# A decoder of six sublayers on one core: the end of a LayerNorm in the attention loop moves from GpSimd to VectorE

## The chip, the cores and the metric

The kernel runs on one core of one Trainium2 chip. The metric is the device time of one execution in microseconds (us). A time that two runs share to within about 0.2% can't be told from no change.

## What is computed

Two decoder layers on x of 8 batches x 100 rows x 512 features, everything in float32. Each layer has a mixing step, a cross-attention to a context of 722 rows per batch, and a feed-forward network. Behind each of these six stands a residual sum and a LayerNorm without weights:

```
def _layernorm(x, axis=-1, eps=1e-05):
    m = jnp.mean(x, axis=axis, keepdims=True)
    v = jnp.var(x, axis=axis, keepdims=True)
    return (x - m) / jnp.sqrt(v + eps)
...
    x = _layernorm(x + _L0_xattn_ref(x, ctx_1024, ...), axis=-1)
...
    x = _layernorm(x + _L1_xattn_ref(x, ctx_1024, mask_BxS2_ik0, ...), axis=-1)
```

The change concerns the LayerNorms behind the two cross-attentions, which have 16 heads of 32 features each.

## The kernel before

Every engine runs a list of instructions of its own, written out by hand, and semaphores order the engines among each other. Each float32 operand of a matmul is split into a high and a low part, and three matmuls (helper `three`, L310 to L312) stand for one product; much of the work of ScalarE (ACT), VectorE (DVE) and GpSimd (POOL) is to make these parts.

The cross-attention of a layer goes over 8 batches b. The first and the last are written out; the six between them are a loop, whose semaphore values are computed from b. In a batch there are 8 steps t = 0 to 7 of two heads each (2t and 2t + 1). The work is staggered: step t computes the scores of heads 2t + 2 and 2t + 3 (`scores`, L1572), from which VectorE takes the row maxima (`head_max`, L1139, and `max_parts`, L1154 and L1156). These are turned by TensorE (`max_turned`, L1580) and set as rows by ScalarE (`max_rows`, L802). Step t also computes the transposed scores of heads 2t and 2t + 1 (`scores_turned`, L1601), of which ScalarE takes the exponentials (L772 and L775 for the even head, L785 and L790 for the odd one). The low parts of the even head come from VectorE (`low_parts`, L1145), those of the odd head from GpSimd (`odd_probs_lo`, L513; in step 4 VectorE makes them too). TensorE multiplies by the values one step later (`weighted`, L1615).

Beside this the context of batch b + 1 is split, in four chunks c = 0 to 3 of 128 x 722: the high parts on ScalarE (`context_hi`, L730), the low parts on GpSimd (`context_lo`, L506), chunk 0 in step 2, chunk 1 in step 3, chunks 2 and 3 in step 4. On ScalarE chunk 3 comes behind the exponentials of head 9 and behind `max_rows` for step 5. In step 5 TensorE begins the keys of batch b + 1 (`keys`), and waits there for all four chunks. The last batch of a layer has no context to split.

The LayerNorm of batch b - 1 lies in batch b. In step 0 VectorE adds the residual into `y` (L1188) and takes mean and variance (`norm_stats`, L1086 and L1088). In step 1 GpSimd takes the inverse root (`root`, L538 and L540), and then `norm_apply` of GpSimd (L542) computes (y - mean) * rstd in two instructions: L545 subtracts and writes `y` back, and L548 multiplies into `x_res`. In step 2 GpSimd adds the bias of the output projection to the rows of batch b (`add_bias`, L555). The normalised rows of batch b - 1 are read again when the layer's last batch is done; the next residual sum in `y` waits for `ln_x`, which the last instruction of the LayerNorm raises. Batch 0 of a layer has no LayerNorm before it, and that of batch 7 is applied behind the loop by VectorE. So GpSimd's `norm_apply` runs 7 times a layer, 14 times in all.

VectorE has a function of the same name (L1090), one instruction (L1093): a tensor_scalar of 100 x 512 that subtracts `mv` and multiplies by `rstd`, two operands with one value a row. The other LayerNorms of the kernel use it.

The order on VectorE in a step of a middle batch is: `head_max(2t + 2)`, `heads_out(t - 2)` (L1161), `head_max(2t + 3)`, `max_parts(t + 1)`, `low_parts(2t)`, and the low parts of keys (L1108 or L1111) in steps 0, 1, 2, 5, 6 and 7.

Of the kernel before, what the change touches and what calls it, by code (L numbers as in the profile page):

```python
# [6 lines left out]
NB, T, D = 8, 100, 512  # L7
# [69 lines left out]
def decoder_kernel(nc, d):  # L77
    fp32, f32r, i32 = mybir.dt.float32, mybir.dt.float32r, mybir.dt.int32
    ACT, ALU, AX = mybir.ActivationFunctionType, mybir.AluOpType, mybir.AxisListType
# [3 lines left out]
    def at(name, shape, dt):  # L83

        n = 4
        for x in shape[1:]:
            n *= x
        t = nc.alloc_sbuf_tensor_at(name, shape, dt, offset=top[0])
        top[0] += -(-n // 32) * 32
        assert top[0] <= LIMIT, (name, top[0], LIMIT)  # L90
        return t
# [6 lines left out]
    with ctx:  # L98
        def sem(name):
            return ctx.enter_context(nc.semaphore(name))  # L100
# [3 lines left out]
        x_res = at("x_res", [T, NB, D], fp32)  # L104
# [3 lines left out]
        y = at("y", [T, 2, D], fp32)  # L108
        stats = at("stats", [T, 2, 6], fp32)
        mv = at("mv", [T, 2, 2], fp32)  # L110
        veps = at("veps", [T, 2, 1], fp32)
        rstd = at("rstd", [T, 2, 1], fp32)
# [135 lines left out]
        ln_eps, ln_rstd, ln_x = sem("ln_eps"), sem("ln_rstd"), sem("ln_x")  # L248
# [5 lines left out]
        def sems(prefix, names):  # L254

            return namedtuple("Sems", names)(*[sem(prefix + n) for n in names.split()])

        A = sems("att_", "ctx_in0 ctx_in1 more_in ctx_hi ctx_even ctx_odd k_mm k_hi k_lo kd_out0 kd_out1 ks_in0 ks_in1 ks_in2 ks_in3 v_mm v_hi v_lo "
                         "q_mm q_hi q_lo q_out0 q_out1 qs_in0 qs_in1 qs_in2 qs_in3 s_mm maxed nm_hi nm t_mm rows_set st_mm exped pt_hi lo_even lo_odd pv_mm "
                         "u_done sums r_done z_done x_done o_sum o_scaled o_biased o_hi o_lo resid_done mask_in mask_done shift "  # L260
                         "mask_out pads")
        F = sems("ffn0_", "p_mm p_hi p_lo h_mm h_act h_hi h_lo acc_mm q_hi q_lo")
        R = sems("ret_", "tables_in q_mm q_raw rot_mm cos sin rope zero kb_hi k_ready x_ready q_hi q_ready v_mm v_hi "
# [5 lines left out]
        def wait(eng, s, v):  # L269

            if isinstance(v, int) and v <= 0:
                return
            eng.wait_ge(s, v)

        def wait_apart(eng, s, v):

            wait(eng, s, v)
            if not isinstance(v, int):
                eng.sem_inc(apart, 1)  # L280
# [215 lines left out]
        def _(pool):  # L496
# [12 lines left out]
            def odd_probs_lo(L, b, t):  # L509

                h = 2 * t + 1
                wait_apart(pool, A.pt_hi, H * (b + NB * L) + h + 1)
                nc.gpsimd.tensor_tensor(pT[:, h % 4, :, T:2 * T], p[:, t % 2, :].rearrange("p (k t) -> p k t", k=NKC),  # L513
                                        pT[:, h % 4, :, 0:T], ALU.subtract).then_inc(A.lo_odd, 1)
# [24 lines left out]
                wait_apart(pool, ln_eps, n + 1)  # L539
                nc.gpsimd.tensor_tensor(rstd[:, s, :], veps[:, s, :], mhalf[0:T, 0:1], ALU.pow).then_inc(ln_rstd, 1)  # L540

            def norm_apply(L, n, b):  # L542

                wait_apart(pool, ln_rstd, n + 1)
                nc.gpsimd.tensor_tensor(y[:, 0, :], y[:, 0, :], mv[:, 0, 0:1].to_broadcast([T, D]), ALU.subtract)\  # L545
                  .then_inc(A.shift, 1)
                wait_apart(pool, A.shift, b + (NB - 1) * L + 1)
                nc.gpsimd.tensor_tensor(x_res[:, b, :], y[:, 0, :], rstd[:, 0, :].to_broadcast([T, D]), ALU.mult)\  # L548
                  .then_inc(ln_x, 1)

            def add_bias(L, b, s, n, done):

                wait_apart(pool, ln_y, n - (0 if s is None else 1))
                s = s or 0
                nc.gpsimd.tensor_tensor(resid[:, s, :], x_res[:, b, :], rows[:, :], ALU.add).then_inc(done, 1)  # L555
# [5 lines left out]
            def attention(L, base):  # L561
                def batch(b, last, first=False):
                    for t in range(PAIRS):
                        if t != 4:
                            odd_probs_lo(L, b, t)
                        if t == 1 and not first:
                            root(base + b - 1, 0)
                            norm_apply(L, base + b - 1, b - 1)
                        if t == 2:
                            add_bias(L, b, None, base + b, A.resid_done)  # L570
                        if t in CONTEXT_AT and not last:
                            for c in CONTEXT_AT[t]:
                                context_lo(L, b + 1, c)
                        if L == 0 and last and t >= 3:
                            split_ffn0(t - 3)
                    if L == 0 and last:
                        pool.wait_ge(w_split, BLOCKS["u2"] + 2)
                    low_values(L, b)

                pool.wait_ge(rows_in, 16 + 32 * L)  # L580
                batch(0, False, first=True)
                with nc.gpsimd.Fori(1, NB - 1) as b:
                    batch(b, False)
                batch(NB - 1, True)
                root(base + NB - 1, 0)
                if L == 0:
                    split_ffn0(5)
# [488 lines left out]
        def _(dve):  # L1076
# [13 lines left out]
            def norm_apply(n, s, src, b):  # L1090

                dve.wait_ge(ln_rstd, n + 1)
                nc.vector.tensor_scalar(x_res[:, b, :], src,  # L1093
                                        mv[:, s, 0:1], rstd[:, s, :], ALU.subtract, ALU.mult).then_inc(ln_x, 1)
# [41 lines left out]
            def attention(L, base):  # L1136
# [5 lines left out]
                def low_parts(b, h):  # L1142

                    dve.wait_ge(A.exped, H * (b + NB * L) + h + 1)
                    nc.vector.tensor_tensor(pT[:, h % 4, :, T:2 * T].rearrange("p (i k) t -> p i k t", i=2),  # L1145
                                            st_view[h % 2].rearrange("p i (k t) -> p i k t", k=HK),
                                            pT[:, h % 4, :, 0:T].rearrange("p (i k) t -> p i k t", i=2), ALU.subtract)\
                      .then_inc((A.lo_even, A.lo_odd)[h % 2], 1)
# [9 lines left out]
                def heads_out(b, t):  # L1158

                    dve.wait_ge(A.pv_mm, PAIRS * (b + NB * L) + t + 1)  # L1160
                    nc.vector.tensor_reduce(heads_sum[:, 2 * t:2 * t + 2, :],  # L1161
                                            psO[0:STACK, 0:4 * T].rearrange("p (e x t) -> p e t x", e=2, x=2), AX.X,
                                            ALU.add).then_inc(A.u_done, 1)
# [27 lines left out]
                def batch(b, last, first=False):  # L1191
                    B = b + NB * L
                    for t in range(PAIRS):
                        if t < PAIRS - 1:
                            head_max(b, 2 * t + 2)
                        if t >= 2:
                            heads_out(b, t - 2)
                        if t == 0 and not first:
                            add_residual(b - 1)
                        if t < PAIRS - 1:  # L1200
                            head_max(b, 2 * t + 3)
                            max_parts(b, t + 1)
                        low_parts(b, 2 * t)
                        if t in KEYS_AT:
                            keys_lo(L, b, *KEYS_AT[t])
                        if t in NEXT_KEYS_AT and not last:
                            keys_lo(L, b + 1, *NEXT_KEYS_AT[t])
                        if t == 0 and not first:
                            norm_stats(base + b - 1, 0, y[:, 0, :])
                        if t == 4:  # L1210
                            low_parts(b, 2 * t + 1)
                    heads_out(b, PAIRS - 2)
                    heads_out(b, PAIRS - 1)
                    if not last:
                        values_lo(L, b + 1, 0)
                        values_lo(L, b + 1, 1)
                        keys_lo(L, b + 1, 1, 1)
                        head_max(b + 1, 0)
                    inverse_sums(b)
                    if not last:  # L1220
                        values_lo(L, b + 1, 2)
                        head_max(b + 1, 1)
                        max_parts(b + 1, 0)
                    outputs(b)
                    if not last:
                        values_lo(L, b + 1, 3)
                        keys_lo(L, b + 1, 2, 0)
                    dve.wait_ge(A.o_hi, B + 1)
                    nc.vector.tensor_tensor(oT.lo[:, :, :], oraw[:, :, :], oT.hi[:, :, :], ALU.subtract)\
                      .then_inc(A.o_lo, 1)  # L1230
                    if not last:
                        values_lo(L, b + 1, 4)
                        values_lo(L, b + 1, 5)
# [750 lines left out]
```

## Time and profile before

| What | Value |
|---|---|
| Median of 3 runs | 2434.18 us (2430.39 to 2434.62) |
| The profiled execution, its time | 2434.62 us |
| The profiled execution, first to last instruction | 2432.8 us |
| TensorE (PE) busy | 2166.8 us, 89% |
| VectorE (DVE) busy | 1067.2 us, 44% |
| ScalarE (ACT) busy | 944.4 us, 39% |
| GpSimd (POOL) busy | 791.2 us, 33% |
| Mean granted clock of TensorE | 0.919 of full speed |

The times of single instructions come from the one profiled execution, so a sum made of them is made against its 2434.62 us. In a row of the timeline the first number is the start in us from the first instruction, the second the duration in us, then engine, line, operation, output<-inputs and shape, the number of instructions merged in the row, and in brackets the idle time of the engine ahead of it and what ended that. A row of a window has its stretch and length, the busy time and count of PE, PEld (weight loads), DVE, ACT and POOL, then PEclk, the DMA share and GB/s. PEclk is the granted clock of TensorE, where 1.00 is 2.4 GHz and 0.50 is 1.2 GHz.

### The profile page before, as it was taken

The numbers are of one execution on the slowest core, as the hardware profiler recorded it, in microseconds if no ns is written. First come the engines' busy times: TensorE is split into PE (matmuls) and PEld (weight loads), VectorE is DVE, ScalarE is ACT, GpSimd is POOL, SyncE is SP. The second block draws the span as 40 slices with busy tenths as digits, with TensorE's granted clock in tenths as the row PEclk, the third lists the DMA queues.
The fourth block names the chain that finished last, engine by engine and source line by source line (L and its number), as shares of the span: only waits on it lengthen the run. The fifth ranks groups of instructions, "written<-read, shape, count | busy, mean of one in ns | idle before, by whom it ended". The sixth has DMA issues, their size and how long they took to land.

```text
span 2432.8 us, 36387 instructions
## 1 busy us (share of the span) xinstructions
PE 2166.8 (89%) x12528; PEld 1992.4 (82%) x12528; DVE 1067.2 (44%) x1728; ACT 944.4 (39%) x1603; POOL 791.2 (33%) x582
## 2 busy tenths in 40 slices
PE   4699999999766899689999999979999999999997
PEld 3688888888655777578888888869999999999996
DVE  8365666555465277445556566646600002000022
ACT  2354555455442244345555555532222223111131
POOL 4433333233433634432233333222222222222222
PEclk9798999999686978889999999979999999999998
DMA  4355455445311100364455454411111111221111
GB/s 154 117 135 136 129 141 156 117 129 138 107 56 31 46 0 0 94 174 134 124 142 139 133 144 135 119 44 60 60 53 60 60 60 52 61 61 60 60 53 43
DMA packets 126422, 226.33 MB, mean 93 GB/s; under 512 B 39896, under 2 KB 77016, under 8 KB 126232
## 3 DMA queue, kind: packets, MB, share of 16 engines
q1 hardware_dynamic: 126360, 225.52, 32.6%
q8 instruction: 37, 0.61, 0.1%
q14 instruction: 25, 0.20, 0.0%
HBM read 169.93 MB, written 55.53 MB: 93 GB/s over the span
## 4 chain that ended last, share of the span: by engine, by line
PE 75%; DVE 9%; POOL 6%; issue 4%; ACT 4%; DMA 1%; SPq 1%; POOLq 0%; DVEq 0%; ACTq 0%
PE psS L310 13%; PE psS L312 13%; PE psS L311 13%; PE psO L1615 5%; PE psJ L310 4%; PE psJ L311 4%; PE psJ L312 4%; PE psS L1572 3%; PE psT L310 2%; PE psT L311 2%; PE psT L312 2%; POOL cT_lo L506 2%; PE psT L1601 2%; PE psS L1601 2%; DVE psS L1139 1%
## 5 line engine op out<-in xcount | busy, mean ns | idle before, releaser
L310 PE MATMUL psS<-hid_hi,fw_hi 128*128 128x400 f32 x1152 | 398.3, 346 | 15.3 <-DVE hid_lo L1498 10.6
L700 POOL TENSOR_TENSOR fw_lo<-raw,fw_hi 128x1024 fp32r<-128x1024 f32 x88 | 216.4, 2460 | 572.9 <-ACT fw_hi L957 572.9
L312 PE MATMUL psS<-hid_hi,fw_lo 128*128 128x400 f32 x1152 | 400.3, 347 | 0.0
L311 PE MATMUL psS<-hid_lo,fw_hi 128*128 128x400 f32 x1152 | 399.8, 347 | 0.0
L513 POOL TENSOR_TENSOR pT<-p,pT 128x600 fp32r<-128x600 f32 x112 | 165.2, 1475 | 618.4 <-ACT pT L785 618.4
L1139 DVE TENSOR_REDUCE psS<-psS 100x1 f32<-100x722 f32 x256 | 234.7, 917 | 198.1 <-PE psS L1572 197.4
L1498 DVE TENSOR_TENSOR hid_lo<-h_act,hid_hi 128x800 fp32r<-128x800 f32 x32 | 32.3, 1082 | 555.9 <-ACT hid_hi L1049 555.9
L310 PE MATMUL psJ<-cT_hi,wk_hi 128*128 128x362 f32 (+1 forms) x512 | 191.0, 373 | 65.1 <-POOL cT_lo L506 39.6
L310 PEld LDWEIGHTS psS<-hid_hi,fw_hi 128*128 128x128 f32 x1152 | 218.1, 189 | 16.3 <-issue 11.2
L312 PEld LDWEIGHTS psS<-hid_hi,fw_lo 128*128 128x128 f32 x1152 | 219.6, 191 | 0.0
L311 PEld LDWEIGHTS psS<-hid_lo,fw_hi 128*128 128x128 f32 x1152 | 218.1, 189 | 0.0
L1572 PE MATMUL psS<-kS,qS 97*100 97x512 f32 (+1 forms) x512 | 158.3, 376 | 61.4 <-ACT qS L802 27.7
L1615 PE MATMUL psO<-pT,vv 128*96 128x200 f32 (+1 forms) x1536 | 200.3, 275 | 2.1 <-DVE heads_sum L1161 1.9
L1615 PEld LDWEIGHTS psO<-pT,vv 128*96 128x96 f32 (+1 forms) x1536 | 176.1, 178 | 11.2 <-DVE pT L1145 1.4
L311 PE MATMUL psJ<-cT_lo,wk_hi 128*128 128x362 f32 (+1 forms) x512 | 180.1, 352 | 0.0
L312 PE MATMUL psJ<-cT_hi,wk_lo 128*128 128x362 f32 (+1 forms) x512 | 179.8, 351 | 0.0
L310 PEld LDWEIGHTS psJ<-cT_hi,wk_hi 128*128 128x128 f32 x512 | 106.7, 208 | 72.5 <-issue 44.0
L1572 PEld LDWEIGHTS psS<-kS,qS 97*100 97x100 f32 x512 | 84.8, 180 | 94.1 <-ACT qS L802 46.2
L957 ACT ACTIVATE fw_hi<-raw 128x1024 fp32r<-128x1024 f32 x88 | 92.9, 1055 | 176.1 <-PE psS L312 172.2
L1062 ACT ACTIVATE h_act<-psS,cols 128x400 f32 (+1 forms) x72 | 39.7, 593 | 211.5 <-PE psS L312 211.4
L1145 DVE TENSOR_TENSOR pT<-psS,pT 128x600 fp32r<-128x600 f32 x128 | 99.2, 775 | 39.6 <-ACT psS L775 39.6
L1161 DVE TENSOR_REDUCE heads_sum<-psO 96x200 f32<-96x400 f32 x128 | 72.1, 563 | 96.4 <-PE psO L1615 95.2
(317 smaller groups left out, 4648.2 us busy)
## 6 DMA issues: line engine op xcount, KB each, us to landing
kS<-k_parts SPq DMA_DIRECT2D x384, 180.5 KB
raw<-ffn_dram SPq DMA_DIRECT2D x88, 512.0 KB, 3.6
k_parts<-kst SPq DMA_DIRECT2D x64, 362.0 KB, 3.3
k_parts<-kst SPq DMA_DIRECT2D x64, 360.0 KB, 2.8
ctx_raw<-ctxT_dram SPq DMA_DIRECT2D x32, 361.0 KB, 3.9
ctx_late<-ctxT_dram SPq DMA_DIRECT2D x28, 361.0 KB, 3.7
qS<-q_parts SPq DMA_DIRECT2D x192, 50.0 KB, 2.2
q_parts<-qst SPq DMA_DIRECT2D x16, 400.0 KB, 2.6
```

The source lines that it names most:

```text
L310: nc.tensor.matmul(out, st[0], mv_[0], start=first, stop=False)
L311: nc.tensor.matmul(out, st[0], mv_[1], start=False, stop=False)
L312: return nc.tensor.matmul(out, st[1], mv_[0], start=False, stop=last)
L513: nc.gpsimd.tensor_tensor(pT[:, h % 4, :, T:2 * T], p[:, t % 2, :].rearrange("p (k t) -> p k t", k=NKC), pT[:, h % 4, :, 0:T], ALU.subtrac ...
L700: nc.gpsimd.tensor_tensor(fw.lo[:, e, :], raw[:, e, :], fw.hi[:, e, :], ALU.subtract)\
L957: nc.scalar.activation(fw.hi[:, e, :], raw[:, e, :], ACT.Copy).then_inc(w_hi, 1)
L1139: nc.vector.tensor_reduce(nraw[:, h % 2:h % 2 + 1], psS[0][0:T, 0:KEYS], AX.X, ALU.max, negate=True)\
L1145: nc.vector.tensor_tensor(pT[:, h % 4, :, T:2 * T].rearrange("p (i k) t -> p i k t", i=2), st_view[h % 2].rearrange("p i (k t) -> p i k t" ...
L1161: nc.vector.tensor_reduce(heads_sum[:, 2 * t:2 * t + 2, :], psO[0:STACK, 0:4 * T].rearrange("p (e x t) -> p e t x", e=2, x=2), AX.X, ALU.a ...
L1572: mm = nc.tensor.matmul(psS[0][0:T, k0:k0 + kn], qS[0:SROWS, h, :], kS[0:SROWS, g % 2, j, k0:k0 + kn], start=True, stop=True)
L1601: mm = nc.tensor.matmul(st_bank[h % 2][0:n, k0:k0 + T], kS[0:TROWS, g % 2, j, KC * k:KC * k + n], qS[0:TROWS, h, :], start=True, stop=True)
L1615: mm = nc.tensor.matmul(psO[0:STACK, 2 * T * e:2 * T * (e + 1)], vv[0:n, k, t, 2 * HD * e:2 * HD * e + STACK], pT[0:n, h % 4, k, :], start ...
```

## The change

GpSimd's `norm_apply` and its call in step 1 go, with the semaphore `A.shift` between its two instructions. VectorE calls its own `norm_apply` in step 3 of every batch but the first, behind `low_parts(6)`. `root` stays on GpSimd in step 1.

```
-            def norm_apply(L, n, b):
-
-                wait_apart(pool, ln_rstd, n + 1)
-                nc.gpsimd.tensor_tensor(y[:, 0, :], y[:, 0, :], mv[:, 0, 0:1].to_broadcast([T, D]), ALU.subtract)\
-                  .then_inc(A.shift, 1)
-                wait_apart(pool, A.shift, b + (NB - 1) * L + 1)
-                nc.gpsimd.tensor_tensor(x_res[:, b, :], y[:, 0, :], rstd[:, 0, :].to_broadcast([T, D]), ALU.mult)\
-                  .then_inc(ln_x, 1)
-
...
                         if t == 1 and not first:
                             root(base + b - 1, 0)
-                            norm_apply(L, base + b - 1, b - 1)
...
                         if t == 4:
                             low_parts(b, 2 * t + 1)
+                        if t == 3 and not first:
+                            norm_apply(base + b - 1, 0, y[:, 0, :], b - 1)
```

## Rows read from the trace of the kernel before

**Rows 1.** The page, part 4: shares of the chain by engine.

```profile
PE 75%; DVE 9%; POOL 6%; issue 4%; ACT 4%; DMA 1%; SPq 1%; POOLq 0%; DVEq 0%; ACTq 0%
```

**Rows 2.** Timeline of POOL in a middle batch of layer 0, steps 1 to 4.

```profile
346.55 1.04 POOL L548 TENSOR_TENSOR x_res<-y,rstd 100x512 f32 x1 [0.28 <-POOL y L545]
347.80 1.46 POOL L513 TENSOR_TENSOR pT<-p,pT 128x600 fp32r<-128x600 f32 x1 [0.21 <-ACT pT L785]
349.22 1.29 POOL L555 TENSOR_TENSOR resid<-x_res,rows 100x512 f32<-100x512 f32 x1
350.48 1.72 POOL L506 TENSOR_TENSOR cT_lo<-ctx_raw,cT_hi 128x722 fp32r<-128x722 f32 x1
352.16 1.46 POOL L513 TENSOR_TENSOR pT<-p,pT 128x600 fp32r<-128x600 f32 x1
353.58 1.76 POOL L506 TENSOR_TENSOR cT_lo<-ctx_raw,cT_hi 128x722 fp32r<-128x722 f32 x1
355.29 3.46 POOL L506 TENSOR_TENSOR cT_lo<-ctx_late,cT_hi 128x722 fp32r<-128x722 f32 x2
```

**Rows 3.** Timeline of ACT, same batch: head 5's high part, high part of chunk 3.

```profile
346.95 0.67 ACT L785 ACTIVATE pT<-psT 128x600 fp32r<-128x600 f32 x1
...
356.07 0.81 ACT L730 ACTIVATE cT_hi<-ctx_late 128x722 fp32r<-128x722 f32 x1
```

**Rows 4.** Timeline of PE, same batch: scores of head 11, turned maxima, first keys.

```profile
353.13 0.58 PE L1572 MATMUL psS<-kS,qS 97*100 97x512 f32 x2 [0.54 <-DVE psS L1139]
...
355.28 0.34 PE L1580 MATMUL psS<-ident,nmx 100*3 100x100 f32 x2
...
358.90 0.64 PE L310 MATMUL psJ<-cT_hi,wk_hi 128*128 128x362 f32 x1 [1.88 <-POOL cT_lo L506]
```

**Rows 5.** Timeline of DVE, same batch: `low_parts(6)` of step 3, `head_max(10)` of step 4.

```profile
349.97 0.77 DVE L1145 TENSOR_TENSOR pT<-psS,pT 128x600 fp32r<-128x600 f32 x1
352.15 0.92 DVE L1139 TENSOR_REDUCE psS<-psS 100x1 f32<-100x722 f32 x1 [1.42 <-PE psS L1572]
```

**Rows 6.** Line L1093 (DVE tensor_scalar): count, duration in ns min/median/max.

```profile
L1093 DVE TENSOR_SCALAR x_res<-y,mv,rstd x34: 514/516/4851, 61.2 to 2429.0; 100x512 f32<-100x512 f32 x29, 100x512 f32 x5
```

**Rows 7.** Timelines of POOL and DVE at two places outside the attention loop.

```profile
777.94 1.43 POOL L626 MEMSET qbd_hi<- 128x1600 f32 x1
779.31 1.43 POOL L627 MEMSET qbd_lo<- 128x1600 f32 x1
...
778.02 2.99 DVE L1093 TENSOR_SCALAR x_res<-y,mv,rstd 100x512 f32<-100x512 f32 x1 [0.28 <-POOL rstd L540]
...
1607.58 4.63 POOL L700 TENSOR_TENSOR fw_lo<-raw,fw_hi 128x1024 fp32r<-128x1024 f32 x2
...
1607.65 4.85 DVE L1093 TENSOR_SCALAR x_res<-y,mv,rstd 100x512 f32<-100x512 f32 x1 [1.07 <-POOL rstd L540]
```

**Rows 8.** Timelines near the start: second of two POOL instructions, DVE tensor_tensor between.

```profile
17.93 2.47 POOL L506 TENSOR_TENSOR cT_lo<-ctx_more,cT_hi 128x722 fp32r<-128x722 f32 x1
...
16.32 2.49 DVE L1281 TENSOR_TENSOR acc<-cin,past 128x800 f32<-128x800 f32 x1
```

**Rows 9.** Step 4 of layer 0's last batch on PE; a window of the middle batch.

```profile
641.79 0.92 PE L1572 MATMUL psS<-kS,qS 97*100 97x512 f32 x2
...
645.71 0.54 PE L1580 MATMUL psS<-ident,nmx 100*3 100x100 f32 x2
...
358.80:360.20 1.40, 1.30 (x4) 1.33 (x5) 0.00 (x0) 0.00 (x0) 0.00 (x0) 0.50 0.00 0
```

**Rows 10.** Timeline of POOL, a batch in which chunk 3 came late.

```profile
1300.29 1.71 POOL L506 TENSOR_TENSOR cT_lo<-ctx_late,cT_hi 128x722 fp32r<-128x722 f32 x1 [0.62 <-ACT cT_hi L730]
```

**Rows 11.** Last batches: step 3 on POOL (layer 0, layer 1), `head_max(10)` (layer 1).

```profile
639.96 1.46 POOL L513 TENSOR_TENSOR pT<-p,pT 128x600 fp32r<-128x600 f32 x1 [10.66 <-ACT pT L785]
...
1571.51 1.47 POOL L513 TENSOR_TENSOR pT<-p,pT 128x600 fp32r<-128x600 f32 x1
...
1572.29 0.92 DVE L1139 TENSOR_REDUCE psS<-psS 100x1 f32<-100x722 f32 x1 [0.66 <-PE psS L1572]
```

More of the change, by code:

```diff
@@ L259, in decoder_kernel @@
                          "q_mm q_hi q_lo q_out0 q_out1 qs_in0 qs_in1 qs_in2 qs_in3 s_mm maxed nm_hi nm t_mm rows_set st_mm exped pt_hi lo_even lo_odd pv_mm "
-                         "u_done sums r_done z_done x_done o_sum o_scaled o_biased o_hi o_lo resid_done mask_in mask_done shift "
+                         "u_done sums r_done z_done x_done o_sum o_scaled o_biased o_hi o_lo resid_done mask_in mask_done "
                          "mask_out pads")
```

## The prediction

> **What bounds the kernel now.** I read the page's chain first. TensorE carries three quarters of it, GpSimd 6% [rows 1], so a change on VectorE and GpSimd matters only where TensorE waits for them. The timelines of one middle batch, engine by engine, show where. TensorE stands still for 1.88 us ahead of the first keys of the next batch, released by GpSimd's `context_lo` [rows 4]. GpSimd is the late one for long: from 347.80 each of its instructions starts some 0.04 us before the end of the one ahead (349.22 against 347.80 + 1.46 = 349.26, and so on), with no pause until 355.29 + 3.46 = 358.75 [rows 2], and the keys start at 358.90 [rows 4]. What starts this run decides whether relief of GpSimd is worth anything. It is the low part of head 5 at 347.80. Ahead of it `norm_apply` ends at 346.55 + 1.04 = 347.59 [rows 2], and ScalarE's high part, which it needs, ends at 346.95 + 0.67 = 347.62 [rows 3]. The two end together.
>
> **What the change removes.** Two GpSimd instructions of 1.04 us with two waits, 14 times. Without them GpSimd is free some 2.5 us earlier, but the run still begins when ScalarE has released it, at 347.8: worth 0.0 us. The bounds are 0 and 0.2 us a batch (the 0.21 us between 347.59 and 347.80, if it was GpSimd's own and not the way of ScalarE's signal). I take 0, since the high part ended 0.18 us before the start. The two last batches have no context to split behind it; I take 0 there as well. No DMA moves, and `root` stays in step 1, so the new wait for `ln_rstd` is met more than 5 us before VectorE comes to it. `y` and `x_res` are next needed in the following batch and behind the loop: a LayerNorm that ends 10 us later in its batch keeps nobody waiting.
>
> **What it adds.** One tensor_scalar of 100 x 512, normally 0.516 us [rows 6], behind `low_parts(6)`, which ends at 349.97 + 0.77 = 350.74. VectorE is then idle until 352.15 [rows 5], so by duration alone it costs nothing: the cover is 1.42 us of idle. The question is whether it keeps its 0.52 us there, since GpSimd is in the middle of its run. The same instruction took 4.85 us once [rows 6], so I looked up its slow instances beside GpSimd. One was issued 0.08 us behind the first of two memsets that follow each other without a pause; these end at 779.31 + 1.43 = 780.74 and it ends at 778.02 + 2.99 = 781.01. The other was issued 0.07 us behind the first of two GpSimd subtractions without a pause, which end at 1612.21; it ends at 1612.50 [rows 7]. Both times it ended 0.27 to 0.29 us behind the second GpSimd instruction, and that pair was not stretched (4.63 us for two). It had not been let in between the two.
>
> So I take it that this instruction waits until GpSimd pauses. A VectorE tensor_tensor does get in between: near the start it ended at 18.81, and the second GpSimd instruction, of a shape that takes 1.72 us in a batch [rows 2], took 2.47 [rows 8]. The moved instruction is of the first kind.
>
> The Trainium skill, page "SBUF — State Buffer", section "Who interferes with whom", says that a VectorE instruction in a 2-port mode (an fp32 tensor_scalar within SBUF is one) and a GpSimd instruction exclude each other, and that the first to issue holds the shared ports for its whole instruction. By that rule the wait ends with the GpSimd instruction that is running, and the sum is that of the second case below, 2439 us; the rows agree that the two exclude each other, and differ on when the wait ends.
>
> **The sum for a middle batch.** (1) The instruction is issued at 350.74, inside `context_lo` of chunk 0. GpSimd goes on through head 7's low part and chunks 1 and 2, which all have their inputs without VectorE. Chunk 2 ends at about 355.29 + 1.73 = 357.02. Chunk 3's high part lies on ScalarE behind head 9, whose scores wait on TensorE for `head_max(10)`, which is queued on VectorE behind the stalled instruction; so GpSimd must pause there. With 0.28 us more the instruction ends at 357.3 instead of 351.3, a duration of 6.6 us. `head_max(10)` starts at about 357.25 instead of 352.15: 5.1 us late. (2) From there the old chain runs again: scores of head 11, turned maxima, row copy, high part of chunk 3, low part of chunk 3, keys. TensorE has had nothing to do since 353.13 - 0.54 = 352.59 [rows 4], 5.6 us by then. A gap of 1.88 us [rows 4] sufficed for the clock of 0.50, 1.2 GHz, behind it [rows 9], so I price this piece at that clock. At full clock from the start of the scores to the end of the turned maxima it took 355.28 + 0.34 - 353.13 = 2.49 us [rows 4]; in the last batch of layer 0, at half clock, 645.71 + 0.54 - 641.79 = 4.46 [rows 9]. That is 2.0 us more. (3) Chunk 3 was ready at 356.07 + 0.81 = 356.88 [rows 3], just as GpSimd came free, so there is 0.1 us of slack, and nearly all of the 5.1 + 2.0 = 7.1 us goes to the keys: they start at 366 instead of 358.90. Behind them TensorE works densely, and comes back to full clock as it did before; I add nothing.
>
> There are 6 middle batches a layer, 12 in all. In 4 of them (chunk 3 at 217.98, 426.62, 1300.29, 1508.66) chunk 3 was already 0.6 us late [rows 10], at half clock; there it costs 6.5. So 8 x 7.1 + 4 x 6.5 = 82.8 us. In the last batch of layer 1 only one GpSimd instruction is in the way: it ends at 1571.51 + 1.47 = 1572.98, the moved one at 1573.26, and `head_max(10)` starts there instead of at 1572.29 [rows 11]: 1.0 us. In that of layer 0 GpSimd is idle for 10.66 us ahead of 639.96 [rows 11]: between 0 and the 1.46 us of that instruction, and I take 0. The sum is 83.8, and 2434.6 + 83.8 = 2518.4. The median of the runs shown is 0.4 us lower: 2518.
>
> **The cases.**
> *VectorE waits for GpSimd's pause* (0.78): 2518. For it: two of two instances beside a pair. Against it: no instance beside more than two, and none with waits between. Its own range is 2497 to 2545. The low end is without the clock (12 x 5.1 + 1.0 = 62). For the high end, each middle batch loses a further 2 us: TensorE does at half clock what takes 2 us at full speed, since its return to full clock comes that much later (83.8 + 24 = 108).
> *It gets in at a boundary further on* (0.06), behind head 7's low part or chunk 1, at 353.6 or 355.3: 1.4 to 3.1 us a batch, 2452 to 2472.
> *It takes its turn* (0.12), this case's other side, not slower by what can be told. It is let in behind chunk 0, at 352.20, as the tensor_tensor was [rows 8]. It ends at 352.5, `head_max(10)` is 0.25 late, and GpSimd's run is stretched by the 0.28 us in which the instruction works, plus about 0.07: 0.35 x 12 = 4.2, so 2439, 0.17% over. It decides from the point that VectorE's wait in step 3 is under 1.5 us. A quarter of this case passes 0.2% by more friction.
> *No collision at all* (0.04): 2434, and if the 0.2 us at 347.6 is GpSimd's, 2432. The trace speaks against it with every instance beside GpSimd.
>
> From this: slower by over 0.2% (which is about what a measurement here can tell from no change) 0.78 + 0.06 + 0.03 = 0.87; within 0.2% 0.11; faster 0.02. The range of 2450 to 2548 takes in the first two cases and leaves out the last two and the far tail.
>
> **What would show it.** In the changed profile: L545 and L548 gone and head 5's low part still released by ScalarE; the 12 instances of L1093 in step 3 with 6 to 7 us each, ending 0.3 us behind chunk 2; a pause of GpSimd between chunks 2 and 3 of about 7 us, where it had none or 0.6; the keys about 18 us behind the start of head 5's low part instead of 358.90 - 347.80 = 11.1; the clock at 0.50 from the scores of head 11 on. If L1093 has 1.5 to 2 us there, it takes its turn and I am wrong by 80 us. If it has 6.6 us and the total is near 2497, the clock step is wrong. If the clock comes back much later behind the keys, the time passes 2545.

## The result, and the profile after

The changed kernel takes 2521.2 us (median of 4, 2520.63 to 2522.58) against 2432.35 us of the kernel before (median of 4): a ratio of 1.0366, 95% interval 1.0348 to 1.0384. It is slower by 89 us, where 2518 was forecast. Its profiled execution took 2518.09 us, 83.5 more than that of before.

The first view is the timeline of GpSimd in a middle batch of layer 0. It answers to [rows 2].

```profile
359.46 1.47 POOL L513 TENSOR_TENSOR pT<-p,pT 128x600 fp32r<-128x600 f32 x1 [2.77 <-ACT pT L775]
360.88 1.31 POOL L546 TENSOR_TENSOR resid<-x_res,rows 100x512 f32<-100x512 f32 x1
362.14 1.76 POOL L506 TENSOR_TENSOR cT_lo<-ctx_raw,cT_hi 128x722 fp32r<-128x722 f32 x1
363.85 1.44 POOL L513 TENSOR_TENSOR pT<-p,pT 128x600 fp32r<-128x600 f32 x1
365.26 1.72 POOL L506 TENSOR_TENSOR cT_lo<-ctx_raw,cT_hi 128x722 fp32r<-128x722 f32 x1
366.94 1.70 POOL L506 TENSOR_TENSOR cT_lo<-ctx_late,cT_hi 128x722 fp32r<-128x722 f32 x1
375.63 1.71 POOL L506 TENSOR_TENSOR cT_lo<-ctx_late,cT_hi 128x722 fp32r<-128x722 f32 x1 [6.99 <-ACT cT_hi L720]
```

The reader is to see three things. The two instructions of the old LayerNorm are gone, and in their place GpSimd is idle for 2.77 us. The run then begins as before, and none of its instructions is longer by more than 0.04 us than it was: nothing was let in between them. And between chunks 2 and 3 there is now a pause of 6.99 us, where chunk 3 had followed within 0.04 us (357.05 against 355.29 + 1.72 = 357.01). The timeline of VectorE in the same batch [rows 5] tells why:

```profile
361.62 0.77 DVE L1135 TENSOR_TENSOR pT<-psS,pT 128x600 fp32r<-128x600 f32 x1
362.31 6.62 DVE L1083 TENSOR_SCALAR x_res<-y,mv,rstd 100x512 f32 x1
368.85 0.91 DVE L1129 TENSOR_REDUCE psS<-psS 100x1 f32<-100x722 f32 x1
```

The moved instruction is issued while chunk 0 is being split and ends at 368.93. Chunk 2 ended at 366.94 + 1.70 = 368.64, so it is 0.29 us behind it, which is what [rows 7] showed. All 12 instances in middle batches have 6.59 to 6.64 us. The maximum of head 10 starts 6.54 us after the issue, where it was 352.15 - 350.74 = 1.41: 5.1 us late. TensorE, same batch [rows 4]:

```profile
369.81 0.92 PE L1564 MATMUL psS<-kS,qS 97*100 97x512 f32 x2 [5.55 <-DVE psS L1129]
...
373.73 0.54 PE L1572 MATMUL psS<-ident,nmx 100*3 100x100 f32 x2
...
377.48 0.64 PE L310 MATMUL psJ<-cT_hi,wk_hi 128*128 128x362 f32 x1 [1.20 <-POOL cT_lo L506]
```

From the scores of head 11 to the end of the turned maxima it takes 374.27 - 369.81 = 4.46 us, to the hundredth what half clock took in [rows 9]. The windows of this batch (columns as in [rows 9], PEclk third from the end) show the clock falling while TensorE has nothing to do, and coming back in the dense keys:

```profile
365.00:367.00 2.00, 0.00 (x0) 0.00 (x0) 2.00 (x1) 1.24 (x2) 2.00 (x3) 1.00 1.02 231
367.00:369.00 2.00, 0.00 (x0) 0.00 (x0) 2.00 (x2) 0.00 (x0) 1.64 (x1) 0.50 0.78 151
...
379.00:381.00 2.00, 2.00 (x12) 1.84 (x11) 0.62 (x1) 0.00 (x0) 0.00 (x0) 0.58 0.00 0
381.00:383.00 2.00, 2.00 (x19) 2.00 (x18) 1.54 (x5) 0.73 (x2) 0.00 (x0) 1.00 0.00 0
```

The keys start 377.48 - 359.46 = 18.0 us behind the start of head 5's low part, instead of 11.1. In the 5 us from the first keys on, the mean granted clock is 0.68 in both kernels (358.90 to 363.90 before, 377.48 to 382.48 after), so the return to full clock behind the keys costs nothing more.

**Where the 83.5 us came from.** I compared the place of the instruction (the end of `low_parts(6)`) from batch to batch in both traces. Batches 1 to 6 of layer 0: 381.8 us against 349.4 before, +32.4. Batches 1 to 6 of layer 1: 380.1 against 346.2, +33.9. From batch 6 to 7: +4.7 in layer 0, +6.5 in layer 1. These twelve make 77.5. From step 3 of layer 1's last batch to its reciprocal: 30.8 against 23.0, +7.8. All the rest is -1.8.

### The profile page after: what moved, and what is told of

Same layout as the page of the kernel before. It is cut to its first block, busy times and chain, and to the rows that moved or that the text cites. A ratio compares the mean times of both kernels' runs of the same rounds, so it can differ in the third digit from the quotient of the medians.

```text
span 2516.3 us, 36343 instructions
## 1 busy us (share of the span) xinstructions
PE 2193.9 (87%) x12528; PEld 2014.5 (80%) x12528; DVE 1147.9 (46%) x1742; ACT 946.2 (38%) x1603; POOL 761.2 (30%) x554
## 4 chain that ended last, share of the span: by engine, by line
PE 75%; DVE 10%; issue 6%; POOL 4%; ACT 3%; DMA 1%; SPq 1%; DVEq 0%; POOLq 0%; ACTq 0%
PE psS L310 13%; PE psS L312 12%; PE psS L311 12%; PE psO L1607 6%; PE psJ L310 4%; PE psS L1564 4%; PE psJ L311 4%; PE psJ L312 4%; PE psT L1593 3%; PE psT L310 3%; DVE psS L1129 2%; PE psT L311 2%; PE psT L312 2%; PE psS L1593 2%; DVE x_res L1083 2%
## 5 line engine op out<-in xcount | busy, mean ns | idle before, releaser
L1564 PE MATMUL psS<-kS,qS 97*100 97x512 f32 (+1 forms) x512 | 165.6, 391 | 119.4 <-DVE psS L1129 81.1
L310 PEld LDWEIGHTS psS<-hid_hi,fw_hi 128*128 128x128 f32 x1152 | 217.9, 189 | 16.3 <-issue 11.3
L1607 PE MATMUL psO<-pT,vv 128*96 128x200 f32 (+1 forms) x1536 | 211.4, 285 | 2.0 <-DVE heads_sum L1151 2.0
L1607 PEld LDWEIGHTS psO<-pT,vv 128*96 128x96 f32 (+1 forms) x1536 | 187.4, 188 | 11.0 <-DVE pT L1135 1.4
L1083 DVE TENSOR_SCALAR x_res<-y,mv,rstd 100x512 f32<-100x512 f32 (+1 forms) x48 | 115.2, 2399 | 6.1 <-POOL rstd L540 5.9
```

What stands on the lines that cost most here:

```text
L310: nc.tensor.matmul(out, st[0], mv_[0], start=first, stop=False)
L1083: nc.vector.tensor_scalar(x_res[:, b, :], src, mv[:, s, 0:1], rstd[:, s, :], ALU.subtract, ALU.mult).then_inc(ln_x, 1)
L1564: mm = nc.tensor.matmul(psS[0][0:T, k0:k0 + kn], qS[0:SROWS, h, :], kS[0:SROWS, g % 2, j, k0:k0 + kn], start=True, stop=True)
L1607: mm = nc.tensor.matmul(psO[0:STACK, 2 * T * e:2 * T * (e + 1)], vv[0:n, k, t, 2 * HD * e:2 * HD * e + STACK], pT[0:n, h % 4, k, :], start ...
```

## The experiments

All are measured against the kernel before on the same chip. Where lines are left out of a diff, they are those of the changed kernel.

**The same instruction one step earlier.**

```
-                        if t == 3 and not first:
+                        if t == 2 and not first:
                             norm_apply(base + b - 1, 0, y[:, 0, :], b - 1)
```

> The changed kernel with VectorE's LayerNorm instruction one step earlier, in step 2, where GpSimd is idle between root and head 5's low part (345.05 to 347.80 in the trace of the kernel before) and VectorE has 0.57 us of idle. Theory (the instruction waits for a pause of GpSimd, and only its place matters): 12 instances of 0.52 to 0.6 us, time within 0.3% of the kernel before, 2428 to 2440 us. Rival (the instruction costs by being on VectorE at all, or needs another resource): the time stays at 2500 us or more.

2432.48 us against 2433.36, ratio 0.9998 (0.9989 to 1.0008). The trace of VectorE in a middle batch:

```profile
345.67 0.59 DVE L1098 SCALAR_TENSOR_TENSOR kst<-psJ,cols,kst 128x360 fp32r<-128x360 f32 x1
346.18 0.54 DVE L1083 TENSOR_SCALAR x_res<-y,mv,rstd 100x512 f32 x1
346.82 0.92 DVE L1129 TENSOR_REDUCE psS<-psS 100x1 f32<-100x722 f32 x1
```

0.54 us instead of 6.62. GpSimd's `root` had ended at 344.80, and its next instruction began at 347.57. So the whole 89 us hang on where the instruction stands, and the move to VectorE as such is worth nothing, in either direction.

**The removal alone.**

```
+                            nc.vector.tensor_scalar(x_res[:, b - 1, 0:1], y[:, 0, 0:1], mv[:, 0, 0:1], rstd[:, 0, :],
+                                                    ALU.subtract, ALU.mult).then_inc(ln_x, 1)
```

> The removal alone: GpSimd's two instructions are gone and VectorE normalises a single column of 512 in step 3, so the other 511 columns of 14 LayerNorms are left out. Theory (the relief of GpSimd is worth nothing, since ScalarE starts its run; one column runs at the plain rate): 2430 to 2435 us, head 5's low part still 0.18 us behind ScalarE. Rival (GpSimd's relief is worth up to 0.2 us a batch): 2429 to 2431 us. If a single column waits for the pause too: about 2520 us.

2432.86 us, ratio 0.9997 (0.9987 to 1.0007). The kernel leaves out 511 of the 512 columns of these 14 LayerNorms. ScalarE's high part ended at 347.02 + 0.66 = 347.68 and GpSimd began 0.18 us later, as before, though it had been idle since `root`. The relief is worth nothing that can be told from noise. A by-catch: the instruction of a single column met the run in the same place and was not held up.

```profile
350.72 0.26 DVE L1204 TENSOR_SCALAR x_res<-y,mv,rstd 100x1 f32 x1
```

**A pause made by hand.** The instruction stays in step 3, and GpSimd waits for it ahead of head 7's low part.

```
+                        if t == 3 and not first:
+                            wait_apart(pool, ln_x, base + b)
                         if t != 4:
                             odd_probs_lo(L, b, t)
```

> The changed kernel, the instruction in step 3 unchanged, but GpSimd waits for it (for ln_x) ahead of head 7's low part, so that GpSimd's run has a pause behind chunk 0. Theory (VectorE is let in as soon as GpSimd pauses, and the length of the unbroken run is the cost): the instruction takes 1.7 to 1.8 us, GpSimd loses 0.4 to 0.5 us, and with 0.4 to 0.7 us a middle batch the time is 2437 to 2442 us. Rival (what costs is that VectorE is late at all, or the longer list of GpSimd's waits): above 2480 us.

2442.77 us, ratio 1.0045 (1.0029 to 1.0061). The median lies 0.8 us above the range of the theory, and 78 us under the changed kernel. VectorE, and then GpSimd, in a middle batch:

```profile
349.65 1.85 DVE L1085 TENSOR_SCALAR x_res<-y,mv,rstd 100x512 f32 x1
```

```profile
349.47 1.75 POOL L506 TENSOR_TENSOR cT_lo<-ctx_raw,cT_hi 128x722 fp32r<-128x722 f32 x1
351.83 1.46 POOL L513 TENSOR_TENSOR pT<-p,pT 128x600 fp32r<-128x600 f32 x1 [0.62 <-DVE x_res L1085]
```

An added wait of 0.62 us on GpSimd takes away some 4.8 us of waiting on VectorE. This is the strongest proof of the mechanism: the instruction, its place and its engine are those of the changed kernel, and only GpSimd's run is broken.

**The same arithmetic in another form.** First with two tensor inputs, then with an odd number of columns.

```
+                    nc.vector.scalar_tensor_tensor(x_res[:, b, :], y[:, 0, :], mv[:, 0, 0:1],
+                                                   rstd[:, 0, :].to_broadcast([T, D]), ALU.subtract, ALU.mult)\
+                      .then_inc(ln_x, 1)
```

> The changed kernel, same place in step 3, but the same arithmetic as one scalar_tensor_tensor that reads rstd as a second tensor from SBUF. Theory (only the one-input form at double rate waits for a pause, a two-input instruction takes its turn behind the GpSimd instruction that is running): about 2 us each instead of 6.6, and 0.5 to 0.8 us a middle batch, 2438 to 2444 us. Rival (every VectorE instruction that meets GpSimd's run waits for its pause): 6.6 us each and about 2520 us. Rival of no waiting at all: 0.69 us each and 2433 us.

2525.74 us, ratio 1.0387 (1.037 to 1.0405). My theory was wrong here and the rival right. The twelve instances, as a group of shape and line:

```profile
L1183 DVE SCALAR_TENSOR_TENSOR x_res<-y,mv,rstd 100x512 f32 x12 | 82.3, 6854 | 0.0
```

```
+                    for lo, hi in ((0, 1), (1, D)):
+                        last = nc.vector.tensor_scalar(x_res[:, b, lo:hi], y[:, 0, lo:hi], mv[:, 0, 0:1], rstd[:, 0, :],
+                                                       ALU.subtract, ALU.mult)
```

> The changed kernel, same place in step 3 and same operation, but in two instructions of 1 and 511 columns, so that the free size is odd and the double rate should not be taken: 0.16 plus 0.69 us, inside VectorE's idle 1.42 us. 
2520.99 us, ratio 1.0366 (1.0349 to 1.0383).

```profile
L1184 DVE TENSOR_SCALAR x_res<-y,mv,rstd 100x511 f32 x12 | 77.0, 6420 | 0.0
```

The twelve instructions of 511 columns ended 0.28 us behind chunk 2, like the 512 columns of the changed kernel (0.29), while the two-input form ended 0.55 us behind it. Where no GpSimd instruction was in the way, in layer 0's last batch, they took 0.54 us against 0.75 for the two inputs. The double rate was kept, so this run did not test what it was to test. It only says that an odd size does not help. The Trainium skill, page "VectorE: DVE Perf Modes", section "Mode 2×_2P — use both read ports for one tensor", allows a size that is odd where source and destination have the same; this trace agrees.

**What is it about the instruction?** Since two inputs waited in the loop, while near the start such instructions were let in [rows 8], I put one instruction more at the end of step 3 into the kernel before, on other tiles, in three forms.

```
+                def extra():
+                    dve.wait_ge(w_split, BLOCKS[("wo0", "wo1")[L]] + 2)
+                    if L == 0:
+                        nc.vector.tensor_tensor(raw[:, 0, 0:D], wk.hi[:, 0, :], wk.lo[:, 0, :], ALU.add)
+                    else:
+                        nc.vector.tensor_tensor(raw[0:T, 0, 0:D], wk.hi[0:T, 0, :], wk.lo[0:T, 0, :], ALU.add)
...
+                        if t == 3 and not last:
+                            extra()
```

> The kernel before, with one VectorE instruction more at the end of step 3 in batches 0 to 6 of both layers, which works on other tiles: a tensor_tensor of two SBUF inputs, 512 columns, of 128 partitions in layer 0 and of 100 in layer 1. Batch 0 is written out with constant waits, batches 1 to 6 are the loop. Theory A (any instruction with two SBUF inputs waits for GpSimd's pause): 6.8 us in all 14. Theory B (a VectorE instruction of 128 partitions takes its turn, one of 100 waits): about 2 us in layer 0, 6.8 in layer 1. Theory C (the semaphore work between GpSimd's instructions in the loop is what shuts VectorE out): about 2 us in batch 0 of both layers, 6.8 in the loops.

One execution, 2532.18 us. By line and shape:

```profile
L1196 DVE TENSOR_TENSOR raw<-wk_hi,wk_lo 100x512 f32<-100x512 f32 x7 | 48.3, 6897 | 0.0
L1194 DVE TENSOR_TENSOR raw<-wk_hi,wk_lo 128x512 f32<-128x512 f32 x7 | 48.3, 6895 | 0.0
```

The second probe has `tensor_scalar(raw[:, 0, 0:D], wk.hi[:, 0, :], cols[:, 0:1], cols[:, 1:2], ...)` in layer 0 and `scalar_tensor_tensor` of `wk.hi`, `cols[:, 0:1]` and `wk.lo` in layer 1.

> As the probe with tensor_tensor, but in layer 0 a tensor_scalar of one SBUF input and two operands of one value a row (the double rate, the form of the change) and in layer 1 a scalar_tensor_tensor of two SBUF inputs, both of 128 x 512. Theory A (both forms wait for the pause): 6.6 us in layer 0 and 6.8 in layer 1. Theory B (128 partitions take their turn): about 2 us in all. Theory C (the loop's semaphore work): about 2 us in batch 0, 6.6 to 6.8 in the loops. If only the double rate waits: 6.6 in layer 0, 2 in layer 1.

One execution, 2528.23 us.

```profile
L1196 DVE SCALAR_TENSOR_TENSOR raw<-wk_hi,cols,wk_lo 128x512 f32<-128x512 f32 x7 | 48.2, 6890 | 0.0
L1194 DVE TENSOR_SCALAR raw<-wk_hi,cols 128x512 f32<-128x512 f32 x7 | 46.4, 6626 | 0.0
```

Theory A holds in both probes. All 28 instances waited for the pause, batch 0 with its constant waits like the loop, 100 partitions like 128. The shortest of the tensor_tensor on 128 partitions had 6.859 us. The two-input forms end 0.55 us behind the last GpSimd instruction and the double rate 0.28, which is the 0.27 us between 6.9 and 6.6.

**Does GpSimd's first power instruction set it?**

```
+            nc.gpsimd.tensor_tensor(rstd[:, 0, :], nmx[:, 0, 0:1], mhalf[0:T, 0:1], ALU.pow).then_inc(apart, 1)
```

> The kernel before with one small GpSimd power instruction (the kind of root) ahead of everything else. In the first 30 us of the kernel before, VectorE's two-input instructions are let in between two GpSimd instructions; in the attention loop they are not. Theory D (after its first power instruction GpSimd no longer lets them in): the instances near the start (L1276, L1281, L1288) now wait for the second GpSimd instruction, and GpSimd's own are no longer stretched (1.70 and 2.34 us instead of 2.47 and 2.97). Rival (something else sets it): the start is as before. The time as a whole: 2432 to 2445 us either way.

One execution, 2431.97 us. GpSimd's pair for the value weights near the start:

```profile
22.98 5.74 POOL L502 TENSOR_TENSOR wv_lo<-raw,wv_hi 128x1024 fp32r<-128x1024 f32 x2
```

That is 2.87 us each, where the pair at 1607.58 took 4.63 for both [rows 7]: VectorE was still let in between. Theory D has fallen.

Its question was also put too narrowly. VectorE is let in between two GpSimd instructions not only near the start: the trace of the kernel before has such instances at 43.14, 725.08, 838.92 and 982.22 us. Two of them, with the GpSimd instructions beside them:

```profile
724.64 2.38 POOL L502 TENSOR_TENSOR rv_lo<-raw,rv_hi 128x1024 fp32r<-128x1024 f32 x1 [8.29 <-ACT rv_hi L723]
725.08 2.16 DVE L1347 CAST f_g_hi<-f_act 128x400 fp32r<-128x400 f32 x1 [0.45 <-ACT f_act L918]
726.98 1.38 POOL L555 TENSOR_TENSOR resid<-x_res,rows 100x512 f32<-100x512 f32 x1
...
982.22 1.56 DVE L1133 TENSOR_TENSOR cT_lo<-ctx_raw,cT_hi 128x722 fp32r<-128x722 f32 x1 [2.01 <-ACT cT_hi L730]
982.96 3.04 POOL L502 TENSOR_TENSOR wk_lo<-raw,wk_hi 128x1024 fp32r<-128x1024 f32 x1
```

The cast of 400 columns takes 0.36 us where nothing is in its way, less than the 0.57 us of a two-input instruction of that size. It ended at 727.24, 0.22 us behind the first GpSimd instruction (724.64 + 2.38 = 727.02), while the second ran on to 728.36. The two-input instruction at 982.22 ended at 983.78, and the GpSimd instruction behind it took 3.04 us instead of 2.33. What distinguishes these from the instances that wait for the end of the run stays open. One rival was not tested: the moment of issue. The instructions of 512 columns that waited for the second or the fourth GpSimd instruction were all issued within 0.19 us of the start of a GpSimd instruction; of those that were let in, most were issued 0.4 us or more behind it. It can't be the whole answer: the instance at 838.92 was let in 0.18 us behind such a start, and one in the changed kernel, at 15.56, 0.09 us behind it. No run moved the instruction within a GpSimd instruction.

**Is it the end of chunk 3 that the keys wait for?** In the kernel before, its low part goes to VectorE.

```
-CONTEXT_AT = {2: (0,), 3: (1,), 4: (2, 3)}
+CONTEXT_AT = {2: (0,), 3: (1,), 4: (2,)}
...
                         if t == 4:
                             low_parts(b, 2 * t + 1)
+                            if not last:
+                                context_lo(L, b + 1, 3)
```

> The kernel before, with the low part of context chunk 3 moved from GpSimd to VectorE, behind the low parts of head 9 in step 4. It checks what the prediction rests on, that the keys wait for the end of chunk 3's low part. Theory: chunk 3's high part is ready at 356.9 in the middle batch, VectorE needs 0.9 to 1.3 us behind GpSimd's chunk 2 (ends at 357.0), so the keys start up to 0.9 us earlier: 2420 to 2430 us. Rival (the keys wait for something else, or head_max(12) behind it comes too late): 2433 us or more.

2418.5 us, ratio 0.9946 (0.993 to 0.9963), faster than both kernels and 1.5 us below the range of the theory. The executions lie at 2407.48 (the profiled one) and 2418.3 to 2419.9. VectorE and then TensorE:

```profile
350.01 0.91 DVE L1133 TENSOR_TENSOR cT_lo<-ctx_late,cT_hi 128x722 fp32r<-128x722 f32 x1 [0.37 <-ACT cT_hi L730]
```

```profile
351.07 0.41 PE L310 MATMUL psJ<-cT_hi,wk_hi 128*128 128x362 f32 x1 [0.95 <-DVE cT_lo L1133]
```

Head 5's low part started at 340.88, so the keys come 10.2 us behind it instead of 11.1, and that is the wait that counts in this stretch. This instruction has two SBUF inputs and would be held up by a run of GpSimd, but is issued when chunk 2 is nearly done (348.41 + 1.72 = 350.13): it takes 0.91 us.

**Both moves in places without a collision.** The instruction in step 2 and chunk 3 on VectorE.

> Both moves to places where they meet no run of GpSimd: the LayerNorm instruction on VectorE in step 2, and the low part of chunk 3 on VectorE in step 4. Theory (the first is worth nothing by itself, as the run with step 2 alone showed, the second what it was worth alone): within 3 us of the 2418.5 us of the run with chunk 3 alone, 2414 to 2422 us. Rival (they add up, since GpSimd is relieved twice, or VectorE is now too full): more than 3 us below or above that.

2423.61 us, ratio 0.9956 (0.9942 to 0.997). That is 5 us above the run with chunk 3 alone and 1.6 us above the range of the theory, which was missed; but the intervals of the two ratios overlap (to 0.9963 there, from 0.9942 here) and its executions lie from 2418.27 to 2430.5. They don't add up; whether the LayerNorm on VectorE costs something beside the other move is open. The lowest median is that of the kernel before with chunk 3's low part on VectorE; that it is faster than this run is not shown.

## Why the prediction was right, and where it was not

**The removal is worth 0.** Right. Head 5's low part still starts 0.18 us behind ScalarE, and the run with the removal alone is 0.9997.

**The instruction waits until GpSimd pauses.** Right, by the 12 instances of 6.59 to 6.64 us (6.6 forecast), by the step 2 run, and by the pause made by hand. Two instances of the trace before carried this, and the reading that they were not let in between was the decisive one. It was right, but "two of two instances beside a pair" was not the whole record. L1093 stands beside a pair of long GpSimd instructions five times in that trace: two more, at 683.59 and 996.45, waited for the second as well, and one was let in behind the first:

```profile
74.87 1.74 DVE L1093 TENSOR_SCALAR x_res<-y,mv,rstd 100x512 f32<-100x512 f32 x1 [0.74 <-POOL rstd L540]
74.95 1.38 POOL L529 MEMSET vv<- 128x1536 f32 x1
76.39 5.07 POOL L531 MEMSET kS<- 3x5776 f32 x1
```

It ended at 76.61, 0.28 us behind the first memset. The second waits for the semaphore of the first, and started 0.06 us behind its end; in the four other pairs the second started 0.03 to 0.06 us ahead of that end. So this instance fits the prediction and shows how short a pause can be. Against it the same trace had the cast at 725.08, at double rate and let in without a pause, which the prediction did not weigh. That the moved instruction would fare like L1093's own earlier instances was right; why it does, and the cast does not, the runs do not show.

The Trainium skill's rule (page "SBUF — State Buffer", section "Who interferes with whom"), that the holder keeps the ports for its whole instruction, fits the last batch of layer 1, where one GpSimd instruction was in the way (1.72 us). With a run of four it would have given 1.7 to 2 us, and every one of the 12 + 12 + 12 + 28 instances of 511 or 512 columns in step 3 (the changed kernel, two inputs, 511 columns, the probes) shows that here the run counts, not the instruction.

**"The moved instruction is of the first kind."** Wrong as a distinction. In step 3 a tensor_tensor and a scalar_tensor_tensor wait just as long, and at 725.08 an instruction at double rate was let in: the form does not decide. The forecast did not hang on it, but with it I would have recommended the wrong cure, and the run with two inputs, 2525.7, shows what it would have brought.

**5.1 us late, then 2.0 for the clock, 0.1 of slack.** Right: 5.1 us, 4.46 us for the piece at half clock, and the keys 6.9 us later than before instead of 7.1. Over twelve middle batches the sum was to be 82.8 and is 77.5. Nearly half of the difference is the step from batch 6 to 7 in layer 0, +4.7 only. The upper end given for the waiting case does not follow from its sum: 2434.6 + 108 is 2542.6, not 2545.

**The last batch of layer 1: 1.0 us.** The mis-sized term. The instruction itself behaved (1.72 us, behind one GpSimd instruction), but TensorE then stood still for 1.30 us instead of 0.43, ahead of the scores of head 11:

```profile
1650.38 0.91 PE L1564 MATMUL psS<-kS,qS 97*100 97x512 f32 x2 [1.30 <-DVE psS L1129]
```

These scores already took 0.91 us, the time of half clock, and in this batch, without keys and values to compute, the clock did not come back. The kernel before has this fall too, but later: it stayed at 1.00 from 1571.60 to 1587.40, 15.8 us behind `low_parts(6)` of this batch, where the changed kernel fell 2.6 us behind it. The traces with two inputs and with 511 columns have the fall at 2.8 and 2.6 us, those of step 2, the pause and the removal alone at 15.9 to 16.0, some 13 us later. That the stall brought the fall forward is likely and not shown: with chunk 3 on VectorE the fall lies at 7.7 and 11.3 us, and the tensor_tensor probe, without such a stall in this batch, has a first fall at 2.7 us, from which the clock was back after 3.4 us. The prediction priced half clock behind the stalls of the middle batches and put it at nothing here. The stretch from step 3 to the reciprocal, before and then after, as windows:

```profile
1571.60:1594.65 23.05, 16.68 (x126) 14.29 (x125) 13.04 (x24) 12.92 (x25) 7.74 (x8) 0.84 0.19 47
```

```profile
1647.80:1678.60 30.80, 25.33 (x126) 22.40 (x125) 14.83 (x25) 13.28 (x24) 7.74 (x8) 0.54 0.15 36
```

The same 126 matmul instructions keep TensorE busy for 25.33 us instead of 16.68 (second number), at a mean clock of 0.54 instead of 0.84. The term measured 7.8 us. The total fits as well as it does (83.5 against 83.8 by the profiled executions) because this term and the middle batches erred in opposite directions, which is luck; by the medians, 89 were measured and 84 forecast.

**The rivals.** Taking turns (2439) and no collision (2434) are excluded in the changed kernel. What stands nearest to the first is the pause made by hand, 2443.

## What to carry to other kernels

Before an elementwise instruction is moved to VectorE, look not only at whether VectorE is idle there but at what GpSimd is doing: in the trace, look for all instances of the same instruction beside back-to-back work of GpSimd, and read whether they end behind the first or behind the last of it. Other instructions are a poor guide, since the same kernel shows both outcomes. Here an idle slot of 1.4 us for an instruction of 0.5 us cost 89 us, and the neighbouring slot 0. Where it can't be moved, a short wait on GpSimd that breaks its run (0.6 us) saves most of it, and what a stall costs depends on what follows it: in the dense keys full clock came back as it had before, in the last batch, without them, it stayed away for 37 us.

## What the runs showed of the hardware that I had not expected

In step 3 an instruction of VectorE on 512 columns from SBUF waits for the end of a whole unbroken run of GpSimd, at double rate (6.6 us) and with two inputs (6.9 us) alike, on 100 and on 128 partitions; one of a single column does not (0.26 us). Between two memsets 0.06 us apart the same instruction was let in. Elsewhere, near the start and up to 982 us, instructions with two inputs and one at double rate were let in between two GpSimd instructions without a pause, and an early power instruction on GpSimd did not change that near the start; the cause stays open. A standstill of TensorE of 1.30 us, where it had been 0.43, was followed by half clock for nearly the whole rest of a batch: 30.8 us at a mean of 0.54.
